# Two passes of a selective scan: 13 instead of 12 of the 32 products with C on GpSimd, and a new order of the front products and of the transfers

### What does this kernel compute?

```python
xi, z = split(einsum('bld,ed->ble', x, in_proj))           # L = 4096, batch 2, d_inner 512
xi = silu(causal_conv4(xi) + conv_b)
dt, Bm, Cm = split(xi @ x_proj.T, [64, 80])                # d_state 16
dt = softplus(dt @ dt_w.T + dt_b)
dA  = exp(dt[..., None] * A)
dBx = (dt * xi)[..., None] * Bm[:, :, None, :]
h[t] = dA[t] * h[t-1] + dBx[t]                             # per channel d and state s
y = einsum('bds,bs->bd', h, c)                             # the products with C, summed over s
y = (y + xi * Dp) * silu(z) @ out_proj.T
```

### Which lines change?

One more unit's product with C goes from VectorE to GpSimd, and the set of these units is another (`P_UNITS`), so there is one more load of a row of C in each chunk. The places of the front products (`AT`), of the evacuations and of the scaling by D are moved by one to a few half steps, and one job changes its PSUM bank. The SyncE queue has its transfers in another order; the four stores of the diagonals of B are no longer issued together, but with other transfers between them. The places of the seven jobs that the last chunk makes for the feed-forward gains (`AT_ROWS`) move too, and the count of these jobs (`job`, `row_job`) is rewritten so that they may stand among the others.

```diff
--- before.py
+++ after.py
@@ -40,17 +40,16 @@
 J_LN, J_X, J_CONV, J_B, J_DT, J_Z = (0, 1), (2, 3, 4, 5), (6, 7, 8, 9), 10, (11, 12, 13, 14), (15, 16, 17, 18)
 J_Y, J_OUT, J_C = (19, 20, 21, 22), (23, 24), 25
 J_UT = (26, 27)
-AT = {J_LN: (0, 2), J_X: (1, 3, 9, 10), J_CONV: (13, 16, 20, 23), J_DT: (32, 35, 44, 49), J_Z: (51, 52, 56, 58),
-      J_Y: (45, 60, 14, 17), J_OUT: (31, 40), J_UT: (25, 26)}
+AT = {J_LN: (0, 1), J_X: (2, 7, 9, 10), J_CONV: (12, 16, 19, 23), J_DT: (32, 35, 46, 49), J_Z: (50, 55, 56, 57), J_Y: (45, 59, 14, 17), J_OUT: (28, 40), J_UT: (25, 26)}
 AT_LN, AT_X, AT_CONV, AT_DT, AT_Z, AT_Y, AT_OUT, AT_UT = (AT[j] for j in (J_LN, J_X, J_CONV, J_DT, J_Z, J_Y, J_OUT, J_UT))
-AT_B, AT_C = 28, 36
+AT_B, AT_C = 28, 37
 NFB = 2
-BANK = (0, 1, 0, 1, 0, 1, 0, 1, 0, 1, 1, 1, 1, 0, 1, 0, 1, 0, 1, 1, 0, 1, 0, 0, 0, 0, 0, 0)
+BANK = (0, 1, 0, 1, 0, 1, 0, 1, 0, 1, 1, 1, 1, 0, 1, 0, 1, 0, 1, 1, 0, 1, 0, 0, 1, 0, 0, 0)
 START = {J_B: AT_B, J_C: AT_C, **{j: g for jobs, gs in AT.items() for j, g in zip(jobs, gs)}}
 FIRST_Z, FIRST_DT, FIRST_C = (40, 42, 44, 46), (33, 35, 37, 38), 47
 FIRST_START = {**START, **dict(zip(J_Z, FIRST_Z)), **dict(zip(J_DT, FIRST_DT)), J_C: FIRST_C}
 FIRST_EXP, FIRST_LNP = (39, 42), (40, 43)
-AT_ROWS = (16, 21, 26, 30, 32, 37, 41)
+AT_ROWS = (12, 17, 24, 28, 32, 38, 55)
 R_MOD, R_BANK = 3, 1
 TAIL = (J_Y[2], J_Y[3], *J_OUT)
 MID = (J_Y[0], J_Y[1], *J_UT)
@@ -60,7 +59,7 @@
 NDA = 3
 NH, NDBX = 8, 4
 W_LAG, T_LAG = 4, 5
-P_UNITS = (2, 3, 5, 9, 13, 15, 16, 19, 20, 22, 23, 27)
+P_UNITS = (1, 2, 5, 9, 10, 13, 15, 16, 18, 20, 22, 27, 31)
 A_FIRST, A_STEP, NA = 19, 3, 5
 A_UNITS = tuple(A_FIRST + A_STEP * i for i in range(NA))
 B_UNITS = tuple(k for k in range(NU) if k not in A_UNITS)
@@ -68,15 +67,15 @@
 D_UNITS = tuple(k for k in range(NU) if k not in P_UNITS)
 ND, NP = len(D_UNITS), len(P_UNITS)
 ACT_LAG, DVE_LAG = 3, 2
-EVAC = (44, 12)
-AT_XI, AT_ZS = (24, 31), (24, 31)
-AT_XN = 17
-AT_EXP = (51, 56)
-AT_LNP = (51, 58)
+EVAC = (44, 11)
+AT_XI, AT_ZS = (23, 31), (23, 31)
+AT_XN = 18
+AT_EXP = (51, 57)
+AT_LNP = (51, 57)
 NORM_STAT, NORM_AGGR, RSTD_S = 4, 5, 8
-AT_XD = (13, 16, 18, 21)
+AT_XD = (15, 19, 20, 21)
 ADD_S = (29, 0)
-U_S = (30, 10)
+U_S = (30, 11)
 BP = 4
 NB = NU // BP
 SINIT = 2
@@ -432,7 +431,9 @@
             body = None if n is None else n - back
             if body == -1:
                 return b, before(FRONT, FIRST_START)
-            more = len(AT_ROWS) if b == R_BANK and (body == NALL or body == NALL - 1 and i in MID) else 0
+            more = 0
+            if b == R_BANK and body is not None:
+                more = len(AT_ROWS) if body == NALL else sum(a < START[i] for a in AT_ROWS) if body == NALL - 1 else 0
             off = nf - nt + before(MID) + before(TAIL) + before(FRONT)
             if body == 0:
                 off += nt - before(TAIL)
@@ -444,8 +445,11 @@
 
         def row_job(e):
 
-            last = Chunk(NPASS - 1, NC - 1, 1)
-            return job(last, next(i for i in MID if BANK[i] == R_BANK))[1] - len(AT_ROWS) + e
+            def count(jobs, end=STEPS):
+                return sum(BANK[k] == R_BANK and START[k] <= end for k in jobs)
+
+            nf, nm, nt = count(FRONT), count(MID), count(TAIL)
+            return Chunk(NPASS - 1, NC - 1, 1).at(nf + nm + nt, nf - nt + e) + count(MID, AT_ROWS[e]) + count(TAIL, AT_ROWS[e])
 
         def wait_filled(eng, ch, i):
             b, k = job(ch, i)
@@ -559,17 +563,17 @@
                 sp.dma_start(b_dram[ch.batch], dbB[B0:B0 + DS, :]).then_inc(S["b_st"], 16)
                 sp.dma_start(c_dram[ch.batch], dbB[B0 + DS:B0 + 2 * DS, :]).then_inc(S["b_st"], 16)
 
-            def store_diagonals(ch):
-
-                wait_drained(sp, ch, J_B)
-                if ch.first():
+            def store_diagonals(ch, n):
+
+                if n == 0:
+                    wait_drained(sp, ch, J_B)
+                if ch.first() and n == 0:
                     sp.sem_inc(S["go"], 1)
                     sp.wait_ge(S["d_init"], 16 * BATCH * NA)
                 s = B0 + A_FIRST - DS
                 by_diagonal = d_dram[ch.batch].rearrange("i (p w) -> i p w", w=DIAG)
-                for n in range(TS):
-                    sp.dma_start(by_diagonal[:, :, n * P], dbB[s:s + A_STEP * (NA - 1) + 1:A_STEP, n * P:(n + 1) * P],
-                                 allow_slow_non_contiguous=True).then_inc(S["d_st"], 16)
+                sp.dma_start(by_diagonal[:, :, n * P], dbB[s:s + A_STEP * (NA - 1) + 1:A_STEP, n * P:(n + 1) * P],
+                             allow_slow_non_contiguous=True).then_inc(S["d_st"], 16)
 
             def load_b(ch, j):
 
@@ -643,7 +647,8 @@
                     sp.wait_ge(S["p_sum"], 2 * PBUF.index(4 + j) + 2)
                     sp.sem_inc(S["go"], 1)
                     load_b(ch, j)
-                store_diagonals(ch)
+                for n in range(TS):
+                    store_diagonals(ch, n)
 
             def load_ffn(ch):
 
@@ -674,43 +679,52 @@
                 if ch.ps == 1 and ch.number() == NCH + 1:
                     wait_filled(sp, ch.go(-2), J_OUT[1])
                     load_out(1)
+                load_d(ch, 0)
                 load_c(ch, 0)
-                load_c(ch, 1)
-                load_d(ch, 0)
                 load_d(ch, 1)
                 if has(ch, 2):
                     load_x(ch.go(2))
                 if not has(ch, 1):
                     load_ffn(ch)
+                load_c(ch, 1)
                 load_b(ch, 2)
                 load_c(ch, 2)
+                load_c(ch, 3)
                 load_b(ch, 3)
-                load_c(ch, 3)
+                if norms(ch, 2):
+                    store_xn(ch.go(2))
                 load_c(ch, 4)
                 load_b(ch, 4)
                 load_c(ch, 5)
+                load_c(ch, 6)
                 load_b(ch, 5)
-                load_c(ch, 6)
-                if norms(ch, 2):
-                    store_xn(ch.go(2))
                 load_c(ch, 7)
                 load_b(ch, 6)
+                load_c(ch, 8)
+                load_c(ch, 9)
+                load_d(ch, 2)
                 if has(ch, 1):
                     store_b(ch.go(1))
-                load_d(ch, 2)
-                load_c(ch, 8)
-                load_c(ch, 9)
-                load_d(ch, 3)
-                load_b(ch, 7)
+                if has(ch, 1):
+                    store_diagonals(ch.go(1), 0)
                 load_c(ch, 10)
                 if has(ch, -1):
                     store_y(ch.go(-1))
+                load_d(ch, 3)
+                load_b(ch, 7)
                 load_c(ch, 11)
+                if has(ch, 1):
+                    store_diagonals(ch.go(1), 1)
+                load_c(ch, 12)
                 load_d(ch, 4)
                 if has(ch, 1):
-                    store_diagonals(ch.go(1))
                     load_b(ch.go(1), 0)
+                if has(ch, 1):
+                    store_diagonals(ch.go(1), 2)
+                if has(ch, 1):
                     load_b(ch.go(1), 1)
+                if has(ch, 1):
+                    store_diagonals(ch.go(1), 3)
 
             def flush(ch):
                 store_y(ch)
@@ -1356,7 +1370,7 @@
                 pool.sem_inc(S["go"], 1)
                 pool.wait_ge(S["lng_in"], 64)
                 pool.sem_inc(S["go"], 1)
-                pool.wait_ge(drain[R_BANK], row_job(len(AT_ROWS)))
+                pool.wait_ge(drain[R_BANK], row_job(len(AT_ROWS) - 1) + 1)
                 Gains(pool, S, 0).branch(0, gain, lng, *(xi[:, i, 0:DM] for i in range(3)))
                 for step in range(3):
                     J.make_base(pool, Chunk(0, 0, 0), step)
```

### Where does the old version spend its time?

One profiled execution on the slowest core, in us unless ns is written; L12 is line 12 of the kernel. 1 busy time (PEld: TensorE's weight loads), 2 busy tenths in 40 slices (PEclk: granted clock), 3 DMA queues, 4 the chain that ended last, 5 costly groups with the idle time before them and its releaser, 6 DMA issues. The chain is left out here.

```text
span 4755.7 us, 67115 instructions
## 1 busy us (share of the span) xinstructions
PE 4485.1 (94%) x24932; PEld 3402.2 (72%) x24932; DVE 3901.4 (82%) x4136; ACT 3099.1 (65%) x5147; POOL 3321.8 (70%) x1559
## 2 busy tenths in 40 slices
PE   8999999999999989999999999998799999999999
PEld 3676666666766666676666667676688888888888
DVE  6999999999999999999999999999854444444442
ACT  6777777777777777777777777777444444444443
POOL 4999999999999999999999999999820000000000
PEclk8999999999999999999999999999999999999999
DMA  8544544344444444444444444445331111010100
GB/s 284 172 141 146 146 139 136 126 134 140 139 146 139 145 134 138 133 136 143 139 138 132 129 132 134 143 143 155 109 118 32 36 32 36 32 36 32 36 23 10
DMA packets 297736, 545.76 MB, mean 115 GB/s; under 512 B 101888, under 2 KB 186624, under 8 KB 262784
## 3 DMA queue, kind: packets, MB, share of 16 engines
q1 hardware_dynamic: 296512, 529.91, 35.9%
q10 hardware_dynamic: 896, 11.54, 0.7%
HBM read 502.77 MB, written 50.14 MB: 116 GB/s over the span
## 5 line engine op out<-in xcount | busy, mean ns | idle before, releaser
L1412 DVE TENSOR_TENSOR_SCAN m_h<-bank,m_state,m_dBx 128x512 f32<-128x512 f32 x1512 | 1843.2, 1268 | 35.1 <-ACT bank L1154 26.9
L871 PEld LDWEIGHTS bank<-ident,m_h 128*128 128x128 f32 x8192 | 984.2, 143 | 414.4 <-issue 348.3
L871 PE MATMUL bank<-ident,m_h 128*128 128x128 f32 x8192 | 1200.4, 277 | 10.2 <-DVE m_h L1420 9.5
L1295 POOL TENSOR_TENSOR m_dBx<-m_u,m_Bs 128x1024 f32<-128x1024 f32 x432 | 1015.9, 2374 | 5.5 <-DMA m_Bs<-b_dram 5.4
L1295 POOL TENSOR_TENSOR m_dBx<-u,m_Bs 128x1024 f32<-128x1024 f32 x432 | 1015.1, 2370 | 4.3 <-DMA m_Bs<-b_dram 4.2
L1306 POOL TENSOR_TENSOR m_h<-m_h,m_Cs 128x1024 f32<-128x1024 f32 x384 | 909.4, 2368 | 102.2 <-ACT m_state L1086 101.4
L1420 DVE TENSOR_TENSOR m_h<-m_h,bank 128x1024 f32<-128x1024 f32 x640 | 768.5, 1201 | 52.6 <-PE bank L853 50.6
L1154 ACT ACTIVATE bank<-m_dt,cols 128x512 f32<-128x512 f32 x864 | 584.9, 688 | 226.5 <-DVE m_h L1412 225.2
L1154 ACT ACTIVATE bank<-dt,cols 128x512 f32<-128x512 f32 x864 | 583.4, 688 | 186.7 <-DVE m_h L1412 184.5
L304 POOL TENSOR_TENSOR mvj<-mvj,norm_c 128x4 f32<-128x4 f32 x16 | 16.5, 1032 | 969.0 <-DVE mvj L265 969.0
L734 PE MATMUL bank<-hT,w_in 128*128 128x512 f32 x1024 | 546.5, 629 | 108.1 <-ACT hT L1001 104.8
(11 more groups left out here) (186 smaller groups left out, 5848.3 us busy)
## 6 DMA issues: line engine op xcount, KB each, us to landing
m_Bs<-b_dram SPq DMA_DIRECT2D x256, 1024.0 KB, 6.5
m_Cs<-c_dram SPq DMA_DIRECT2D x384, 256.0 KB, 3.7
m_dg<-d_dram SPq DMA_DIRECT2D x160, 256.0 KB, 4.1
xx<-in_x SPq DMA_DIRECT2D x16, 512.0 KB, 5.4
xn_dram<-xx SPq DMA_DIRECT2D x16, 512.0 KB, 4.6
yb_dram<-m_ysb SPq DMA_DIRECT2D x16, 512.0 KB, 5.0
xx<-xn_dram SPq DMA_DIRECT2D x16, 512.0 KB, 3.8
x_dram<-m_ysb SPq DMA_DIRECT2D x16, 512.0 KB, 4.9
```

The source lines that it names most:

```text
L871: mm = pe.matmul(YB[b][:, o:o + P], h[:, k % NH, m, tok:tok + P], ident[:, :], start=(s == 0 and o == 0), stop=False, is_transpose=True, s ...
L1295: pool.tensor_tensor(dBx[:, dbx_ring(ch, k) % NDBX, :, :], u[ch.batch][:, m, :], Bs[:, k // BP % 2, k % BP, :].unsqueeze(1).broadcast_to(( ...
L1412: dve.tensor_tensor_scan(o, decays, share, initial, ALU.mult, ALU.add).then_inc(S["scan"], 1)
```

### What were the times without the change?

| | |
|---|---|
| time, median of 3 runs | 4755.26 us (4753.46 to 4758.93) |
| time of the profiled execution | 4757.54 us |
| its span | 4755.7 us |
| TensorE busy | 4485.1 us, 94% |
| VectorE (DVE) busy | 3901.4 us, 82% |
| ScalarE (ACT) busy | 3099.1 us, 65% |
| GpSimd (POOL) busy | 3321.8 us, 70% |

### Faster or slower?

New time over old: 0.9951, so close to no change.

| | before | after |
|---|---|---|
| time, median of 5 runs each | 4756.49 us (4753.46 to 4758.93) | 4732.36 us (4731.46 to 4733.91) |
| ratio | | 0.9951, 95% interval 0.9939 to 0.9962 |
| span of the profiled execution | 4755.7 us | 4731.7 us |

What follows compares the result with a forecast made beforehand. GpSimd was to set the pace of the Mamba chunks: at most 1.2 us a chunk to gain, 0.7 us of waiting stays, 32 x 0.5 = 16 us off, hence 4740 us, range 4712 to 4783 us.

Steps and rivals of the forecast that it cites:

- What bounds the stage: Mamba passes: VectorE's work falls to 100.2 us a chunk, GpSimd's rises to 103.4 and sets the pace; gain at most 38 us.
- The waits that stay: GpSimd in the Mamba passes: 0.7 us a chunk of waiting stays, so the chunk gets 0.5 us shorter, 16 us in all.
- What comes behind the stage: Work behind the Mamba chunks: the prediction gave no term for it and called the feed-forward stage untouched.
- One more load of a row of C and single diagonal stores are off the path: Transfers in the Mamba passes: the added load and the separately issued stores were given no cost.
- The strongest way to the other side: Ring of four dBx tiles: if about 2 us of GpSimd's waits stay, chunk 105.4 us, kernel 4781 us; slower 0.25.

### Why was the prediction right, and where its steps were not?

The forecast was 4740 us, range 4712 to 4783, faster; measured were 4732.36 us, from 4756.49. The direction and the bound behind it held. Two terms of the sum were off, with opposite signs, and one piece was called harmless that is not. That the number came within 8 us is in part luck: up to the last of GpSimd's sums for dt, which mark the same place in every odd chunk, the kernel won 41.7 us where 16 were forecast, and it lost 17.7 us behind it, where the forecast had nothing.

**What bounds the stage: right.** The forecast read that VectorE (101.4 us a chunk) and GpSimd (101.0 us) share the bound in the Mamba stage, that moving one product with C brings them to 100.2 and 103.4 us, and that GpSimd would then set the pace with at most 1.2 us a chunk to gain. The chunk went from 104.6 to 103.4 us and GpSimd is busy 2993.18 of 2996 us in the window 265 to 3261 us: it runs its 44 operations a chunk one behind the other, 2.32 us from start to start. The Trainium skill, page "Perfetto Trace Analysis", section "GPSIMD Engine Instruction", tells to time GpSimd by start-to-start spacing, not by the printed duration; this trace agrees, since the mean duration of the products rose from 2.37 to 2.39 us while the spacing stayed at 2.32 us, and only the spacing adds up to the chunk (44 x 2.32 = 102.1 us, as the timeline of a forward chunk has it; in a chunk of the first pass come four small operations of the input norm).

**The waits that stay: wrong, too cautious.** The forecast left 0.7 us of waiting a chunk and so took 0.5 us of gain, 16 us. Nothing stayed: GpSimd, which had waited 89.4 us for the saved state and 8.1 us for rows of B between 265 and 3261 us, has no wait at all in that window, and the first and last sum for dt of the odd chunks moved from 3148.5 to 3112.0 us apart, 36.5 us less. With the 5.2 us won before the first of them, the kernel was 41.7 us ahead at the last one. So each chunk gave 1.2 us, all that the forecast had called possible; the 5.2 us lie ahead of the chunks that it counted.

**What comes behind the stage: left out.** The forecast ended its sum with the chunks. One of the units that went to GpSimd is the last of the chunk, unit 31. Behind the last chunk GpSimd now waits 11.54 us for the last scan before that product, and only afterwards makes the gains and the base for the feed-forward net, for which VectorE waits 16.03 us. From the last sum for dt to the end the kernel takes 1461.0 us, before 1443.3: 17.7 us are given back, and 41.7 - 17.7 = 24.0 us is the measured gain. With the gains put ahead of that product and nothing else changed, the kernel took 4722.4 us, 10 us less. So the order at this place costs 10 us; the other 8 us of the 17.7 were not taken apart by a run. The other kernels agree: each one that has unit 31 on GpSimd and its gains behind it takes 1460 us or more from the last sum for dt (1461.4 with unit 18 given back to VectorE, 1464.1 with the old places, 1460.1 with the diagonal stores together, 1473.0 with the 13 units as the only change), and the one with the new places but the old set of units and the old transfers takes 1443.6.

**"One more load of a row of C and single diagonal stores are off the path": wrong for the stores.** They are off the path only because they are placed singly, as the change has them. (The load of C was not tried by itself.) With the four stores of the diagonals put back together, and all else as changed, the kernel took 4781.1 us, 49 us more. In a row they take 5.95 us to issue in the one in-order queue of SyncE and stand ahead of the loads of B with which the next chunk begins; GpSimd then waits 1.5 us a chunk, and 32 x 1.5 = 48 us. The kernel before has them together as well and paid only 8.1 us of such waits in the window from 265 to 3261 us. With the same order of the transfers and the 13 units they came to 40.3 us. So what costs 0.3 us a chunk beside an engine with 3.6 us of slack costs about 1.5 us once the slack is gone.

**The strongest way to the other side: the sum was right, the wait was another.** The forecast said that about 2 us a chunk of GpSimd's waits, in the order of the two engines through the ring of dBx tiles, might stay and make the kernel slower (4781 us). In the changed kernel they did not. With the 13 units and nothing else of the change, GpSimd waits 2.3 us a chunk, though not for the ring or the saved state but for rows of B (40.3 us) and C (24.2 us), and the kernel took 4817.5 us, 64 us slower than before. About half of that came in the chunks (105.7 us each), the rest in the last chunk and behind it.

**The main cause.** The time fell because the chunk of the Mamba passes went from 104.6 to 103.4 us, down to the bare work of GpSimd: its work rose by one product (2.3 us) a chunk, and its 97.5 us of waits for the state and for rows of B in the window fell to nothing, about 3.4 us a chunk. This takes the parts of the change together. Alone, the 13 units cost 64 us and the new places gave nothing (4750.8 us, ratio 0.9998, 0.9988 to 1.0007). With the units and the new transfers but the old places the kernel took 4765.4 us, and with twelve of the 13 units and all the rest 4742.9 us. So from the 13 units alone on, the new order of the transfers is worth 52 us, then the new places 33 us; with both in place the thirteenth unit is worth 10 us. These sizes hold for this order of steps alone: the same places gave nothing while GpSimd had slack and waited for VectorE's state (94.8 us in the window, before 89.4), and 33 us once GpSimd set the pace. Whether the twelve units in their new choice, with the new transfers and the old places, are already faster than the kernel before was not run; of the new order of the transfers only the stores were tried by themselves, and which of the places matter is open.

### What carries over to other kernels?

Where two engines share a bound, the bare work of the slower one after a move gives the best case, and here GpSimd came within 0.1 us a chunk of it. Whether it is reached depends on what feeds that engine, so the order in the DMA queue has to be redone with the split, and a burst of small stores must not stand ahead of the load that the new pacing engine needs next. After moving work to another engine, look at the seam behind the loop as well: the last moved item may stand ahead of other work in that engine's program, which in this kernel cost 10 us beside a net gain of 24.

### What did the runs show of the hardware that was not expected?

Issuing the same small store (2.5 KB from five partitions, scattered into DRAM) took 0.77 us in the median (0.75 to 0.79 over 116 of them) when other transfers or pauses stood between two of them, and 1.72 us in the median, up to 2.43, when four stood in a row. The rows (duration ns min/median/max), first of the changed kernel, with the stores placed singly, then of the kernel with the four put together again:

```profile
L575 SPq DMA_DIRECT2D d_dram<-m_dbB x116: 750/767/794, 267.8 to 3257.3; - x116
```

```profile
L575 SPq DMA_DIRECT2D d_dram<-m_dbB x113: 755/1721/2430, 263.2 to 3200.3; - x113
```

One addition of VectorE with both inputs in SBUF (128x1024, `x` plus `jy`) took 1.23 us while GpSimd stood still, and once 3.34 us, in the kernel that makes the gains ahead of unit 31's product: there GpSimd's product (3388.47 us, 2.34 us long) began just ahead of it (3388.55 us). The Trainium skill, page "SBUF — State Buffer", section "Who interferes with whom", has a VectorE instruction with two SBUF inputs contend with a GpSimd instruction that reads SBUF, and one with at most one SBUF input, outside the 2-port perf modes, not. The trace agrees on both sides, the first in one instance: this addition lost 2.1 us, while the scans and the products with C, which read one operand from PSUM, kept their 1.27 and 1.20 us beside a GpSimd that was busy all the time.
